# A graph attention layer: h turned by VectorE and HBM instead of TensorE, from graph 6 on

## What was changed

From graph 6 on h is no longer transposed by TensorE. GpSimd makes the deviation's reciprocal and the shift (minus the mean times that reciprocal) three steps earlier than the old h; ScalarE makes h with both and the maximum in one activation; VectorE turns its squares of 32; SyncE puts them to HBM in four transfers and fetches them back in one; ScalarE rounds h_hi from the fetched tile, and GpSimd instead of VectorE subtracts for h_lo. The first six graphs keep the old way, with a ring of four rows for h instead of two. The h transposes leave the rotation of the PSUM banks, which makes 12 uses a pair of what were 14.

```diff
-EVEN_USES = ["h_t", "qk0", "o", "qk1", "qk2", "v"]
-ODD_USES = ["av0", "av1", "h_t", "qk0", "o", "qk1", "qk2", "v"]
+EVEN_USES = ["qk0", "o", "qk1", "qk2", "v"]
+ODD_USES = ["av0", "av1", "qk0", "o", "qk1", "qk2", "v"]
...
+H_BY_PE = 6
...
             def step(s):
+                if there(s + 5) and s + 5 >= H_BY_PE:
+                    fetch_h(s + 5)
                 if there(s + 3):
                     load_adj(s + 3)
+                if there(s + 6):
+                    put_h_aside(s + 6)
                 if there(s - 5):
                     store(s - 5)
...
+            def put_h_aside(graph):
+                n = h_place(graph, ASIDE_RING)
+                sp.wait_ge(s_h_turned, graph - H_BY_PE + 1)
...
+                places = h_aside[n].rearrange("(j a) (i f) -> i a j f", j=squares, i=squares)
+                for i in range(squares):
+                    sp.dma_start(places[i], h_turned[i * SQUARE:(i + 1) * SQUARE, h_place(graph, 2), :, :, :
+                                                     ].rearrange("a j t n -> a j (t n)")).then_inc(s_h_aside[n], DMA)
+
+            def fetch_h(graph):
+                n = h_place(graph, ASIDE_RING)
+                sp.wait_ge(s_h_aside[n], squares * h_landed(graph, ASIDE_RING))
...
+                sp.dma_start(h_moved[:, h_place(graph, 2), :, :, :].rearrange("p i t n -> p (i t n)"),
+                             h_aside[n]).then_inc(s_h_moved[h_place(graph, 2)], DMA)
...
+            def shift_of_h(graph):
+                place = graph % RING
+                pool.wait_ge(s_small, 4 * graph + 3)
+                nc.gpsimd.tensor_tensor(shift[:, place, :], minus_mean[:, place, :], rstd[:, place, :],
+                                        ALU.mult).then_inc(s_small, 1)
...
+            def rest_of_h(graph):
+                pool.wait_ge(s_h_hi, graph + 1)
+                nc.gpsimd.tensor_tensor(h_part_squares(h_lo, graph), moved_squares(graph),
+                                        h_part_squares(h_hi, graph).bitcast(F32), ALU.subtract).then_inc(s_h_rest, 1)
...
             def step(s):
                 if there(s - 1):
                     normalise(s - 1)
-                if there(s + 6):
-                    scale_of_h(s + 6)
-                if there(s + 5):
-                    make_h(s + 5)
-                if there(s + 6):
-                    root_of_h(s + 6)
+                if there(s + 8):
+                    scale_of_h(s + 8)
+                    root_of_h(s + 8)
+                    shift_of_h(s + 8)
+                if there(s + 4) and s + 4 >= H_BY_PE:
+                    rest_of_h(s + 4)
...
-                if there(s + 4):
-                    transpose_h(s)
+                if s + 4 < H_BY_PE:
+                    transpose_h(s + 4)
...
+            def make_h(graph):
+                place = graph % RING
+                act.wait_ge(s_small, 4 * graph + 4)
...
+                nc.scalar.activation(h_rows[:, graph % H_RING, :], x_in[:, graph % X_RING, :], ACT.Relu,
+                                     scale=rstd[:, place, :], bias=shift[:, place, :]).then_inc(s_h, 1)
...
                     round_o(s - 5)
                 if there(s + 1):
                     copy_v(s)
+                if there(s + 7):
+                    make_h(s + 7)
                 if s % 2 and there(s - 4):
                     round_o(s - 4)
                 if there(s + 4):
-                    round_h(s)
+                    round_h(s + 4)
...
+            def turn_h(graph):
+                dve.wait_ge(s_h, graph + 1)
...
+                nc.vector.transpose(
+                    h_turned[:, h_place(graph, 2), :, :, :].rearrange("p j t n -> p t j n"),
+                    h_rows[:, graph % H_RING, :].rearrange("p (t j n) -> p t j n", t=tiles, j=squares)
+                    ).then_inc(s_h_turned, 1)
...
                 if there(s - 1):
                     invert(s - 1)
-                if there(s + 4):
-                    rest_of_h(s)
+                if 0 <= s and s + 4 < H_BY_PE:
+                    rest_of_h(s + 4)
                 if there(s - 1):
                     factors(s - 1)
                 if there(s):
                     bias_scores(s, 2)
                     bias_scores(s, 3)
+                if there(s + 6) and s >= 0:
+                    turn_h(s + 6)
                 if there(s - 5):
                     make_out(s - 5)
```

More of the change, by code:

```diff
@@ L17 @@
 X_RING = 12
+H_RING = 4
 V_RING = 8
@@ L26 @@
 BANKS = 4
-EVEN_USES = ["h_t", "qk0", "o", "qk1", "qk2", "v"]
-ODD_USES = ["av0", "av1", "h_t", "qk0", "o", "qk1", "qk2", "v"]
+EVEN_USES = ["qk0", "o", "qk1", "qk2", "v"]
+ODD_USES = ["av0", "av1", "qk0", "o", "qk1", "qk2", "v"]
 USES = [(0, name) for name in EVEN_USES] + [(1, name) for name in ODD_USES]
-AHEAD = {"av0": -5, "av1": -4, "h_t": 4, "o": -5, "v": 2}
+AHEAD = {"av0": -5, "av1": -4, "o": -5, "v": 2}
+H_BY_PE = 6
 BY_PE = 3
@@ L42 @@
 TURN, SCORE = "turn", "score"
-TILE_BANKS = {3: ((TURN, 2), (TURN, 0), (TURN, 0)), 2: ((SCORE, 0), (SCORE, 1), (SCORE, 2)),
+TILE_BANKS = {3: ((TURN, 0), (TURN, 2), (TURN, 2)), 2: ((SCORE, 0), (SCORE, 1), (SCORE, 2)),
               1: ((SCORE, 0), (SCORE, 1), (SCORE, 2))}
-AV_BANKS = {6: (TURN, 3), 5: (TURN, 1), 4: (SCORE, 3), 3: (TURN, 3), 2: (TURN, 1)}
-LAST_AV_BANKS = ((TURN, 3), (TURN, 2), (SCORE, 0))
-O_BANKS = {7: (TURN, 0), 6: (TURN, 2), 5: (TURN, 1), 4: (TURN, 2), 3: (TURN, 0), 2: (SCORE, 3), 1: (TURN, 0)}
+AV_BANKS = {6: (TURN, 1), 5: (TURN, 3), 4: (SCORE, 3), 3: (TURN, 1), 2: (TURN, 3)}
+LAST_AV_BANKS = ((TURN, 1), (TURN, 0), (SCORE, 0))
+O_BANKS = {7: (TURN, 2), 6: (TURN, 0), 5: (TURN, 3), 4: (TURN, 0), 3: (TURN, 2), 2: (SCORE, 3), 1: (TURN, 2)}
 EXP_ORDER = [t * 4 + j for half in (0, 2) for t in range(3) for j in (half, half + 1)]
@@ L107, in attention_layer @@
         rstd = sb("rstd", [RING, 1])
-        h_rows = sb("h_rows", [2, width])
+        shift = sb("shift", [RING, 1])
+        h_rows = sb("h_rows", [H_RING, width])
+        h_turned = sb("h_turned", [2, squares, tiles, SQUARE])
+        h_moved = sb("h_moved", [2, squares, tiles, SQUARE])
         h_hi = sb("h_hi", [2, tiles, PAIR, nodes], F32R)
@@ L131, in attention_layer @@
                  for n in range(ASIDE_RING)]
+        h_aside = [nc.dram_tensor(f"h_aside{n}", [128, width], F32, kind="Internal").ap()
+                   for n in range(ASIDE_RING)]
         ps_scores = [ctx.enter_context(nc.psum_tensor(f"ps_scores{j}", [128, 512], F32))
@@ L144, in attention_layer @@
         s_moved = [sem(f"s_moved{s}") for s in range(2)]
+        s_h_aside = [sem(f"s_h_aside{s}") for s in range(ASIDE_RING)]
+        s_h_moved = [sem(f"s_h_moved{s}") for s in range(2)]
         s_fetched_last = sem("s_fetched_last")
@@ L154, in attention_layer @@
         s_h_t = sem("s_h_t")
+        s_h_turned = sem("s_h_turned")
+        s_h_rest = sem("s_h_rest")
         s_qk = sem("s_qk")
@@ L192, in in_bank @@
         def in_bank(step, name):
-            if step < 0 and name == "h_t":
-                return ps_scores[step % quads]
             return ps_turn[turn(step, name) % BANKS]
@@ L226, in channels, with h_bank, h_landed, h_place @@
             return slice(c * 128, (c + 1) * 128) if n in "qk" else slice(0, width)
+        def h_bank(graph):
+            return ps_scores[graph] if graph < 4 else in_bank(graph - 4, "o")
+        def h_landed(graph, ring):
+            return DMA * ((graph - H_BY_PE) // ring + 1)
+        def h_place(graph, ring):
+            return (graph - H_BY_PE) % ring
+        def wait_for_h_lo(eng, graph):
+            if graph < H_BY_PE:
+                eng.wait_ge(s_h_lo, graph + 1)
+            else:
+                eng.wait_ge(s_h_rest, graph - H_BY_PE + 1)
+        def h_part(part, graph):
+            return part[:, graph // PAIR % 2, :, graph % PAIR, :]
+        def h_part_squares(part, graph):
+            return h_part(part, graph).rearrange("p t (i n) -> p t i n", i=squares)
+        def moved_squares(graph):
+            return h_moved[:, h_place(graph, 2), :, :, :].rearrange("p i t n -> p t i n")
         def av_bank(graph):
@@ L275, in step @@
                     put_aside(s - 1)
+            def put_h_aside(graph):
+                n = h_place(graph, ASIDE_RING)
+                sp.wait_ge(s_h_turned, graph - H_BY_PE + 1)
+                if graph - ASIDE_RING >= H_BY_PE:
+                    sp.wait_ge(s_h_moved[h_place(graph - ASIDE_RING, 2)], h_landed(graph - ASIDE_RING, 2))
+                places = h_aside[n].rearrange("(j a) (i f) -> i a j f", j=squares, i=squares)
[5 more added lines that the diff above has]
+                sp.wait_ge(s_h_aside[n], squares * h_landed(graph, ASIDE_RING))
+                if graph - 2 >= H_BY_PE:
+                    sp.wait_ge(s_h_rest, graph - 2 - H_BY_PE + 1)
+                sp.dma_start(h_moved[:, h_place(graph, 2), :, :, :].rearrange("p i t n -> p (i t n)"),
+                             h_aside[n]).then_inc(s_h_moved[h_place(graph, 2)], DMA)
```

(114 more changed lines are left out.)

## The program it belongs to

```python
# x: 128 graphs x 128 nodes x 384; adj: 128 x 128 x 128; 12 heads of 32
h = jnp.maximum(_layernorm(x, axis=-1), 0.0)
q = (h @ Wq.T).reshape(B, N, 12, 32)
k = (h @ Wk.T).reshape(B, N, 12, 32)
v = (h @ Wv.T + bv).reshape(B, N, 12, 32)
a = jnp.einsum('bnhd,bmhd->bhnm', q, k) * 384 ** -0.5 + adj[:, None, :, :]
a = jnp.where(jnp.all(a == 0, axis=-1)[..., None], -jnp.inf, a)
a = jnp.nan_to_num(jax.nn.softmax(a, axis=-1))
o = jnp.einsum('bhnm,bmhd->bnhd', a, v).reshape(B, N, 384)
return x + o @ Wo.T + bo
```

## Where the time went without the edit

| what | value |
|---|---|
| median of 3 runs | 1111.08 us (1110.67 to 1111.21) |
| profiled execution: its own time, span | 1112.16 us, 1110.4 us |
| TensorE (PE) busy | 1089.8 us, 98% |
| VectorE (DVE) busy | 1053.7 us, 95% |
| ScalarE (ACT) busy | 886.8 us, 80% |
| GpSimd (POOL) busy | 825.5 us, 74% |
| q1, SyncE's transfers: share of 16 DMA engines | 47.5% |
| q10, ScalarE's transfers: share of 16 DMA engines | 25.9% |

### Its profile

The page is one execution under the profiler, slowest core; times in us unless marked ns, Lnnn a source line. Parts: engine busy times, 40 slices in busy tenths (PEclk is TensorE's granted clock), DMA queues, the critical chain, the costliest instruction groups (busy, mean ns, idle before and its releaser), DMA issues.

```text
span 1110.4 us, 37846 instructions
## 1 busy us (share of the span) xinstructions
PE 1089.8 (98%) x12324; PEld 1023.8 (92%) x12324; DVE 1053.7 (95%) x4235; ACT 886.8 (80%) x3858; POOL 825.5 (74%) x1159
## 2 busy tenths in 40 slices
PE   6799999999999999999999999999999999999998
PEld 6689999999999999999999999999999999999996
DVE  5899999999999999999999999999999999999986
ACT  4878878888887887887788788888878878877875
POOL 5677777777787787787787777777877877877864
DMA  5378778777777787777777787787777877777764
GB/s 187 97 246 256 231 246 265 215 247 244 239 254 242 240 257 232 246 257 231 241 254 229 240 266 225 246 259 224 250 241 240 257 243 233 263 232 241 234 206 133
DMA packets 147379, 260.56 MB, mean 235 GB/s; under 512 B 16240, under 2 KB 131184, under 8 KB 147184
## 3 DMA queue, kind: packets, MB, share of 16 engines
q1 hardware_dynamic: 129328, 160.62, 47.5%
q10 hardware_dynamic: 17856, 97.53, 25.9%
HBM read 134.61 MB, written 123.47 MB: 232 GB/s over the span
## 4 chain that ended last, share of the span: by engine, by line
PE 93%; issue 2%; POOL 2%; ACT 2%; DVE 1%; DMA 0%; ACTq 0%; POOLq 0%
PE ps_turn L445 70%; PE ps_scores L496 10%; PE ps_turn L507 8%; PE ps_turn L458 5%; ACT probs L708 1%; POOL probs L350 1%; DVE scores L867 0%; POOL v_rows L367 0%; POOL h_rows L334 0%; DMA x_in<-in_x 0%; POOL rstd L327 0%; PE ps_turn L614 0%; PE ps_scores L458 0%; PE ps_scores L445 0%; ACT attn_t L736 0%
## 5 line engine op out<-in xcount | busy, mean ns | idle before, releaser
L708 ACT ACTIVATE probs<-scores,minus_max 128x128 f32<-128x128 f32 x1536 | 598.6, 395 | 97.8 <-DVE minus_max L867 97.8
L350 POOL TENSOR_TENSOR probs<-probs,factor 128x512 f32<-128x512 f32 x381 | 386.2, 1042 | 263.6 <-DVE factor L900 263.6
L867 DVE CUSTOM_DVE_ANT_0 scores<-ps_scores,adj_in 128x128 f32<-128x128 f32 x1536 | 343.8, 286 | 4.0 <-PE ps_scores L496 4.0
L708 ACT ACTIVATION_READ_ACCUMULATOR probs<-scores,minus_max 128x1 f32 x1536 | 297.2, 193 | 0.0
L876 DVE TENSOR_REDUCE max_abs<-scores 128x12 f32<-128x1536 f32 x128 | 223.3, 1744 | 0.2
L885 DVE STREAM_TRANSPOSE turned<-probs 128x1536 f32<-128x1536 f32 x125 | 221.2, 1770 | 0.4
L445 PE MATMUL ps_turn<-h_hi,w_k_hi 128*128 128x256 f32 x576 | 167.4, 291 | 4.0 <-ACT v_rows L691 3.2
L445 PE MATMUL ps_turn<-h_hi,w_q_hi 128*128 128x256 f32 x576 | 167.2, 290 | 1.4 <-DVE h_lo L854 1.2
L445 PE MATMUL ps_turn<-h_hi,w_q_lo 128*128 128x256 f32 x576 | 162.6, 282 | 0.0
L445 PE MATMUL ps_turn<-h_lo,w_q_hi 128*128 128x256 f32 x576 | 162.6, 282 | 0.0
L445 PE MATMUL ps_turn<-h_lo,w_k_hi 128*128 128x256 f32 x576 | 161.9, 281 | 0.0
(11 more groups left out here) (86 smaller groups left out, 2373.8 us busy)
## 6 DMA issues: line engine op xcount, KB each, us to landing
aside<-turned SPq DMA_DIRECT2D x500, 192.0 KB, 4.0
attn_t<-aside ACTq DMA_DIRECT2D x124, 768.0 KB, 6.0
x_in<-in_x SPq DMA_DIRECT2D x128, 192.0 KB, 4.7
out_rows_dram<-out_rows SPq DMA_DIRECT2D x128, 192.0 KB, 3.3
adj_in<-in_adj SPq DMA_DIRECT2D x128, 64.0 KB, 4.0
turned<-aside SPq DMA_DIRECT2D x1, 768.0 KB, 4.4
w_q<-in_L_gnn_Wq SPq DMA_DIRECT2D x1, 576.0 KB, 5.3
w_k<-in_L_gnn_Wk SPq DMA_DIRECT2D x1, 576.0 KB, 6.4
```

The costliest lines, as they stand in the source:

```text
L350: nc.gpsimd.tensor_tensor(probs[:, b, of, :], probs[:, b, of, :], factor[:, b, of].unsqueeze(2).to_broadcast([128, quads, nodes]), ALU.mul ...
L708: last = nc.scalar.activation(probs[:, b, h, :], scores[:, b, h // quads, h % quads, :], ACT.Exp, scale=-1.0, bias=minus_max[:, b, h // qu ...
L867: last = nc.vector.tensor_tensor_reduce(out=scores[:, graph % 2, t, j, :], in0=ps_scores[j][:, t * nodes:(t + 1) * nodes], in1=adj_in[:, p ...
```

## Timing with the edit

Change in run time: +4.0%.

The changed kernel takes 1156.49 us (median of 4 runs, 1148.48 to 1162.01) against 1111.14 us; the ratio is 1.0401, with a 95% interval of 1.0356 to 1.0446. It is 45 us slower, and its runs lie 13.5 us apart where those of before lay within 1.2 us.

The account below looks back on a forecast made before the run. TensorE (busy all 600 us) and VectorE (583.34) were both taken to set the pace. Some 0.13 us a pair over 61 pairs adds 8 us to 1111.14, with nothing for landings; predicted 1118 us, range 1099 to 1135.

Parts of the forecast that it names:

- the share: DMA engines in the steady stretch: share of 0.77 grows by about a fifth by bytes, to some 0.92.
- landings might lengthen: Transfers under the higher DMA share: landings could take longer; nothing added for it in the likeliest case.
- TensorE's saved transposes: TensorE from graph 6: loses three transposes a graph, 39.3 us in 72 graphs, at most 0.55 us each graph; runs ahead.
- VectorE's growth: VectorE each graph: loses 0.41 us subtraction, gains about 0.44 us transposition, some 0.1 us more reciprocal exposed; roughly 0.13 us growth.
- h between the two o_hi copies: ScalarE's odd steps: h activation, about 0.4 us, keeps second o_hi ending near 518.9; some 0.13 us a pair stays.
- The other side that the prediction named: ScalarE reaches second o_hi sooner: 0.47 us a pair goes, only 0.26 us is added; 13 us less, 1098 us.

## Review

### Why the prediction was right in direction and wrong in size

It forecast a slower kernel, 1118 us in a range of 1099 to 1135, and 1156.49 us was measured, 45 us above before where 7 were forecast. (Its own sum, 8 us on 1111, gives 1119; it said 1118.)

- **Main cause: the data of h's trip through HBM.** With the trip left out the kernel took 1130.26 us, with all its transfers at a quarter of their data 1131.92, in full 1156.49. So the full amount costs 25 us against a quarter of it and 26 against none. In full the DMA share of the steady stretch was 0.89, the fetched h took up to 8.4 us to land, and ScalarE waited for it 12 times, 17.7 us in 600; at a quarter the share was 0.80, h landed within 6.4 us, and ScalarE waited twice, 0.8 us. The prediction foresaw the share (0.92 against 0.77 before) and that landings might lengthen, and then added nothing for it. That is the step that failed: a term put at nothing measured 26 us.
- **A part of these 26 us is TensorE's clock.** In the kernel before TensorE was busy all 600 us of the steady stretch and its granted clock was 1.00. In the profiled execution of the change (1162.01 us) TensorE waits, and four times after the first 100 us its clock fell to 0.50; a pair with such a fall took 18.44 us instead of 17.07, so the four are worth 5 to 6 us, an estimate. Without the trip no such fall came after the first 61 us. The execution of the change with the highest granted clock, 0.999, was also the fastest, 1148.48 us, still 18 above the kernel without the trip. The prediction had no term for this.
- **Of the trip, the amount counted here, and not the number of transfers or its lead.** With the trip at a quarter of its data all five transfers a graph stayed, and SyncE's issue time hardly moved (6.8 us a graph against 7.0). With the trip one step earlier the ratio to before stayed at 1.0369, and late landings hit the attention weights instead (25.4 us of waits in place of 8.1, in its longest execution). Whether bytes, packets or SyncE's in-order wait for a put to land counts most stays open: the quarter trip lowers all three. With the four puts of the attention weights moved to ScalarE its waits for h all but went (0.4 us) at a DMA share of 0.88, so SyncE's queue may have a part in it; but that kernel was slower, 1200.89 us, and gave every transfer more time.
- **The put's short runs move fewer bytes a nanosecond; what that costs in time no run shows.** The put moves h in runs of 384 bytes. In the trace a packet of 384 bytes took 24.4 ns on average and one of 512 bytes (the adjacency, which is loaded and not put) 28.3 ns, 15.7 and 18.1 bytes a ns. The Trainium skill, "DMA: Bandwidth & Descriptors", section Specifications, asks for at least 512 bytes for the full rate; the trace agrees in direction, with 13% between the two.
- **Right: TensorE's saved transposes bring nothing as long as VectorE grows and waits.** Without the trip TensorE was busy 578.9 us of the steady 600, where it had been busy for all of them, and the kernel was still 19 us slower than before. VectorE's growth was mis-sized. The factor now follows the reciprocal with 0.34 us from the reciprocal's start to the next score, where it was 0.62 with the subtraction of h_lo between them, and the transposition of h holds VectorE for 0.49 us: 0.34 + 0.49 - 0.62 = 0.21 us a graph, not 0.13.
- **Right in mechanism, off in size: h between the two o_hi copies keeps VectorE waiting.** Twice a pair ScalarE rounds o (o_hi) and VectorE then subtracts; the change puts ScalarE's activation for h between the two. It holds ScalarE for 0.60 us, not the 0.4 assumed, so the second wait is 0.40 us instead of about 0.21. The Trainium skill, "ScalarE: Activation LUTs", section What ACT_TABLE_LOAD costs, gives 186 ns and 0.833 ns a column, and about 93 ns for each of scale and bias that is read from a tile; the estimate from that page is 692 ns for this activation, and the trace agrees with 707 from start to end. Without the trip a pair takes 17.07 us against 16.84 before, where 0.13 us more were forecast; over 61 pairs that is 14 of the 19 us that this kernel loses to the one before. Most of the rest falls in the first twenty graphs, and its cause stays open. With h behind both copies as well, the pair takes 16.57 us and the kernel 1100.62.
- **The two parts do not add.** With the full trip, moving h behind both copies left the time at 1156.02 us, because the transfers and their queue, and not the engines' order, then set the pace: they have 52% of its chain, and ScalarE's waits for h went from 17.7 to 35.4 us in 600. So the trip costs 26 us with h between the copies and 55 with h behind them (1156.02 less 1100.62).
- **The other side that the prediction named**, 1098 us if ScalarE reached the second copy sooner, is nearly the 1100.62 us of the kernel without the trip and with h moved. The closeness is partly luck: a pair gained 0.27 us (16.84 to 16.57), 16 us over 61 pairs, and some 6 us were lost outside the steady pairs. The engines could have given most of it; with the trip it was not seen.

### What to carry to other kernels

A mean DMA share of 0.77 was not room for a fifth more: the added data made its own landings late and those of an old transfer too (ScalarE waited 6 times for the attention weights, before never). Test such a plan first with the transfers at full count and a fraction of the data, then with them left out, and separately from the engines' order; here the 30 us of the engines' order showed only when the 26 us of the trip were gone. An activation put between two links of another engine's relay cost most of its length here (0.50 of 0.60 us a pair), on an engine that was 81% busy. And where a change lets TensorE wait, its granted clock is worth a look: here it fell, and the four falls came to 5 to 6 us.

### What the runs showed of the hardware that was not expected

- Issuing a transfer was not always cheap: on SyncE one put of the attention weights took from 0.30 to 2.41 us to issue in the changed kernel, and on ScalarE an issue of 1.51 us held the next exponential back. The Trainium skill, "DMA: Bandwidth & Descriptors", section Issuing engines are not separate DMA queues, says that issuing from several engines saves only the issue time, which is usually small; the run with 496 puts moved to ScalarE agrees that nothing more is moved by it (268 GB/s in the steady stretch against 277), and shows the issue time costing ScalarE 37.5 us in 600.
- Moving one activation by one place in ScalarE's order was worth 30 us without the trip (1130.26 to 1100.62) and nothing with it (1156.49 to 1156.02).
- VectorE's transposition of 128x384 held it for 0.49 us until its next instruction, 0.07 more than a quarter of the 1.69 us for which the one four times its size held it.
- TensorE's granted clock fell to 0.50 at 524.80, after TensorE had waited 1.35 us for ScalarE; the kernel before, with TensorE busy all 600 us of the steady stretch, shows no such fall.
